# Blank rows of the expert regions: counted copies at the end, or fixed lots during the attention

### What is the reference?

```python
x = x + tanh(g_xattn[0]) * attention(layernorm(x), ctx_1024, ctx_1024, Wq, ..., bo)   # 8 batches of 256 tokens
h = layernorm(x)                                     # T = 2048 tokens of 256 numbers
weights, selected = sparsemixer(h @ router_w.T)      # the two chosen experts of a token
for e in range(8):
    hid = silu(h @ w_gate[e].T) * (h @ w_up[e].T)
    out = out + dense_w[:, e:e + 1] * (hid @ w_down[e].T)
x = x + tanh(g_ffn[0]) * out
```

### What does the change do?

SP lays blank rows in all eight regions during the attention, in eight lots of 256 rows of each region and a tail of 128 rows. Lots 0 to 2 are issued in body 1, lot b + 1 in body b from 2 to 6, the tail in body 6, each behind the transfers of the values. A scatter waits for the lots. The eight copies at counted addresses, the two instructions of VectorE that make these addresses, and the waits for the copies are gone.

```diff
+    regions = xs[0:E * REGION, :].rearrange("(e p) r -> e p r", e=E)
...
-        def pad_regions(eng, experts):
-
-            eng.wait_ge(pad_done, 1)
-            for e in experts:
-                row = eng.value_load(pad[0:1, e:e + 1], min_val=0, max_val=ROWS - P)
-                eng.dma_start(xs[bass.ds(row, P), :], blanks[e * P:(e + 1) * P, :]).then_inc(padded, 16)
...
+            def lay_blanks(lot):
+                if isinstance(lot, int) and lot < 3:
+                    sp.wait_ge(blank_out, 16)
+                else:
+                    sp.wait_ge(blanked, 32 * lot)
+                apart(sp, passed)
+                for half in range(2):
+                    sp.dma_start(regions[4 * half:4 * half + 4, bass.ds(lot * S, S), :],
+                                 blanks.rearrange("(e p) r -> e p r", p=S)).then_inc(blanked, 16)
...
                     values_in(b + 1)
+                if isinstance(b, int) and b == 1:
+                    for lot in range(3):
+                        lay_blanks(lot)
+                if not isinstance(b, int) or 2 <= b <= B - 2:
+                    lay_blanks(b + 1)
+                if isinstance(b, int) and b == B - 2:
+                    sp.dma_start(regions[:, T:REGION, :], blanks.rearrange("(e p) r -> e p r", p=P)).then_inc(blanked, 16)
...
-            pad_regions(sp, range(0, E, 2))
...
             sp.wait_ge(scattered, 64 * B)
-            sp.wait_ge(padded, 16 * E)
...
-            pad_regions(act, range(1, E, 2))
...
-            nc.vector.tensor_copy(cnt[:, :], p_count)
-            step(nc.vector.tensor_tensor(pad_f[:, :], p_count[0:1, :], cst[0:1, C_REGION:C_REGION + E], ALU.add))
-            nc.vector.tensor_copy(pad[:, :], pad_f[:, :]).then_inc(pad_done, 1)
+            step(nc.vector.tensor_copy(cnt[:, :], p_count))
...
             def scatter(b, choices=range(TOPK), tiles=range(TT)):
                 pool.wait_ge(place_done, b + 1)
                 pool.wait_ge(xn2_copied, b + 1)
+                pool.wait_ge(blanked, 32 * (b + 3) if not isinstance(b, int) or b < B - 3 else 32 * B + 16)
```

More of the change, by code:

```diff
@@ L175, in flamingo_block @@
         cnt = sb("cnt", [P, E])
-        pad_f = sb("pad_f", [1, E])
-        pad = sb("pad", [1, E], I32)
         tab = sb("tab", [1, 4 * TILES])
@@ L287, in flamingo_block @@
             "route_step", "member_done", "rank_done", "place_step", "place_done", "scattered"))
-        zero_done, blank_done, blank_out, spare_out, cnt_done, pad_done, padded = (sem(n) for n in (
-            "zero_done", "blank_done", "blank_out", "spare_out", "cnt_done", "pad_done", "padded"))
+        zero_done, blank_done, blank_out, spare_out, cnt_done, blanked = (sem(n) for n in (
+            "zero_done", "blank_done", "blank_out", "spare_out", "cnt_done", "blanked"))
         tab_step, tab_done = sem("tab_step"), sem("tab_done")
```

### What did one profiled run look like?

How to read it: one execution, slowest core, us unless ns; L and a number is a source line. 1 busy time by engine, 2 the same in 40 slices (tenths; PEclk the granted TensorE clock), 3 DMA queues, 4 the chain that set the end, 5 groups by cost and what they waited for, 6 DMA issues and landing times.

```text
span 547.2 us, 18935 instructions
## 1 busy us (share of the span) xinstructions
PE 485.4 (89%) x6772; PEld 425.1 (78%) x6773; DVE 392.7 (72%) x1341; ACT 268.8 (49%) x816; POOL 174.6 (32%) x145
## 2 busy tenths in 40 slices
PE   1977999899999999999997623999999999999991
PEld 1956889789888898898886622788888888888881
DVE  5764768868787787787868675897667667666661
ACT  3655265464463654737536452444544554454440
POOL 3443022252261431614507050223322332332232
PEclk9998999989999999999998955999999999999997
DMA  8559267263551633625429972133223323332321
GB/s 292 191 174 280 73 191 237 90 192 73 170 170 58 216 77 136 184 64 176 100 80 365 415 264 86 30 58 60 50 47 58 55 50 49 58 49 47 58 37 21
DMA packets 38496, 69.47 MB, mean 127 GB/s; under 512 B 4656, under 2 KB 22832, under 8 KB 36912
## 3 DMA queue, kind: packets, MB, share of 16 engines
q1 hardware_dynamic: 31168, 58.95, 34.4%
q0 software_dynamic: 7152, 9.34, 10.0%
q10 hardware_dynamic: 128, 0.53, 0.4%
HBM read 38.62 MB, written 22.86 MB: 112 GB/s over the span
## 4 chain that ended last, share of the span: by engine, by line
PE 78%; DVE 9%; issue 5%; ACT 3%; DMA 2%; POOL 1%; SPq 1%; POOLq 0%; DVEq 0%; ACTq 0%
PE pj L815 20%; PE pj L605 16%; PE po L844 10%; PE pj L596 8%; PE pj L715 5%; PE ps L632 5%; PE po L651 5%; PE ps L836 4%; PE ps L807 2%; DVE soft L1099 2%; PE pj L691 1%; ACT soft L894 1%; PE pj L615 1%; DMA expert_rows<-blank_rows 1%; DVE toks L1069 1%
## 5 line engine op out<-in xcount | busy, mean ns | idle before, releaser
L815 PE MATMUL pj<-gu,xg_t 128*128 x468 | 127.5, 410 | 1.1 <-DVE xg_t L1436 1.1
L1570 POOL DMA_INDIRECT out<-y,w_out x39 | 61.0, 1564 | 152.5 <-DVE y L1423 136.1
L894 ACT ACTIVATE soft<-soft,s_min 128x64 f32<-128x64 f32 x256 | 85.4, 336 | 44.3 <-DVE s_min L1099 44.3
L815 PEld LDWEIGHTS pj<-gu,xg_t 128*128 128x128 f32 x468 | 83.5, 192 | 15.2 <-issue 1.5
L1023 ACT ACTIVATE hid_t<-ps 128x512 fp32r<-128x512 f32 x39 | 23.4, 599 | 94.5 <-PE ps L836 94.5
L1431 DVE TENSOR_TENSOR w_down<-w_d,w_down 128x1024 fp32r<-128x1024 f32 x39 | 47.8, 1226 | 27.6 <-ACT w_down L1009 27.6
L844 PEld LDWEIGHTS po<-w_down,hid_t 128*128 128x128 f32 x468 | 61.2, 191 | 4.6 <-DVE hid_t L1441 1.6
L1500 POOL TENSOR_TENSOR soft<-soft,s_inv 128x512 f32<-128x512 f32 x32 | 34.7, 1084 | 90.3 <-DVE s_inv L1106 90.1
L844 PE MATMUL po<-w_down,hid_t 128*128 128x256 f32 x468 | 62.2, 283 | 1.4 <-DVE hid_t L1441 1.4
L1099 DVE CUSTOM_DVE_ANT_0 soft<-ps,cst 128x64 f32<-128x64 f32 x256 | 39.7, 220 | 19.0 <-PE ps L632 18.7
L605 PE MATMUL pj<-xln_t,w_qkv 128*128 128x256 f32 x384 | 51.5, 292 | 1.8 <-DVE xln_t L1157 1.5
(11 more groups left out here) (147 smaller groups left out, 753.8 us busy)
## 6 DMA issues: line engine op xcount, KB each, us to landing
k_n<-k_n SPq DMA_DIRECT2D x64, 128.0 KB, 2.3
values_by_token<-by_turns SPq DMA_DIRECT2D x16, 512.0 KB, 2.6
gu<-in_wgu SPq DMA_DIRECT2D x8, 1024.0 KB, 10.9
xg<-expert_rows SPq DMA_DIRECT2D x39, 129.0 KB, 2.0
w_d<-in_wd SPq DMA_DIRECT2D x8, 512.0 KB, 9.8
toks<-in_x_perm SPq DMA_DIRECT2D x8, 256.0 KB
cx<-in_ctx_t SPq DMA_DIRECT2D x8, 256.0 KB, 4.6
toks<-in_x SPq DMA_DIRECT2D x8, 256.0 KB
```

Of the source, the lines that this page charges most:

```text
L815: mm = nc.tensor.matmul(out[:, :], xg_t[:, slot, xpart, c * P:(c + 1) * P], gu[:, bass.ds(col + (wpart * WGU + at + c * F), F)], start=(k ...
L894: ins = nc.scalar.activation(soft[:, n, k, :], soft[:, n, k, :], ACT.Exp, bias=s_min[:, n, k:k + 1], scale=-1.0, accum_out=s_sum[:, n, k:k ...
L1570: pool.indirect_dma_start(out_rows, bass.IndirectOffsetOnAxis(ap=w_out[:, out, 1:2].bitcast(I32), axis=0), y[:, out % 2, :], None, compute ...
```

### How fast was the old version?

| what | value |
|---|---|
| time, median of 3 runs | 549.12 us (549.03 to 550.98) |
| profiled execution | 549.04 us |
| its span | 547.2 us |
| busy PE, DVE, ACT, POOL | 485.4, 392.7, 268.8, 174.6 us |
| moved by the transfer engines | 69.47 MB, mean 127 GB/s |
| stretch 300 to 334 us | PE 14.08 us busy, granted clock 0.70 |

### What happened to the run time?

The edit cost 30.2% of the run time.

The changed kernel takes 714.73 us, the kernel before 549.08 us in runs on the same chip: 1.3016 times as long, 95% interval 1.2968 to 1.3065. The forecast was 564 us, 8 in 10 between 551 and 582. The direction held; the loss was eleven times the one forecast (166 us instead of 15).

What follows compares the result with a forecast made beforehand. The prediction took a chain of transfers to bound the kernel where the change removes work. It summed 549 - 2.6 (end) + 9 (first lots) + 4 (later lots) + 5 (last lot and tail) to about 564 us, 8 in 10 between 551 and 582.

Steps and rivals of the forecast that it cites:

- The direction: Whole kernel: slower than 549 us, at 564 us; chance 0.82 of slower by over 0.5%.
- the rate of the copies: Blank copies in the attention: about 320 GB/s if the transfer engines are full, from earlier copies at 48% and 154 GB/s.
- the first three lots: Attention: 6.3 MB queued behind the values' read at 107.28 take about 20 us, to roughly 129; some 9 us lost.
- The later lots: Attention: each 2.1 MB takes about 7 us and the latency; after slack, about 1 us a batch over four batches.
- the last one with the tail: End of the attention: the last lot with the 3.1 MB tail takes 10 us and delays the last batch by about 5.
- the slack of GpSimd: Later scatters in the attention: slack takes most of each wait, leaving about 1 us a batch over four batches.
- The copies at the counted addresses: Start of the experts: without them the first tile's split starts at 334.13 instead of 336.68, giving back about 2.6 us.
- the place of the first wait: Attention: the scatter at 114.66 waits for all three lots; the softmax piece at 119.70 moves to about 134.
- The other outcome that the prediction named: Transfers well above 320 GB/s, GpSimd's slack swallows every wait: 546.4 us; chance 0.07 of faster by over 0.5%.

### Why was the prediction wrong?

**The main cause.** The new copies, all but the last, have four pieces in their outermost dimension, one for each of four regions, and run on four of the 16 transfer engines: between 136 and 160 us, with nothing else running, the share of the transfer engines was 0.25 at 110 GB/s, with four packets under way at a time. With copies cut into 8 pieces it was 0.52 at 217 GB/s, into 16 pieces 1.00 at 328 GB/s, and the time fell from 714.7 to 647.3 and 608.5 us with the same bytes and waits (8 pieces: one run). The form of the copies costs 106 of the 166 us. The Trainium skill has this under "DMA: Bandwidth & Descriptors", section "Why a DMA increments its semaphore by 16 and not by 1": the number of engines is the largest one up to 16 that divides the sizes of the slowest dimension larger than 1 on both sides. The three shares agree with it.

**The step that failed: the rate of the copies.** The prediction put them at 320 GB/s, from the copies at the end of the kernel before (48% of the transfer engines busy at 154 GB/s), and so the first three lots at 20 us and their end at 129. They ran at 110 GB/s and took some 64 us, and the scatter behind them came at 172.31. The later lots, put at 7 us each, held their scatters for 20 to 23 us, and the last one with the tail, put at 10, for 29. The rate had been read from copies of one contiguous piece of 128 rows; it was carried over to copies of another form, and the access pattern in the diff was not looked at for how many pieces it offers.

**The step that failed second: the slack of GpSimd.** The later lots were to cost about 1 us a batch, as slack was to take most of each wait. The only reader that the prediction timed was TensorE, which wants the softmax piece 6.6 us after it began (119.70 to 126.29 in the kernel before). That was the wrong reader. VectorE transposes the piece first, 1.8 us after it was ready, and all that VectorE does next stands behind. Its line in the kernel before, then the scatter and the transpose of a body with copies cut in 16 (start us, us, engine, line, operation, idle before and what ended it):

```profile
122.57 0.70 DVE L1113 STREAM_TRANSPOSE soft_t<-soft 128x512 f32<-128x512 f32 x1
...
178.13 1.05 POOL L1523 DMA_INDIRECT expert_rows<-toks,place  x1 [7.46 <-DMA expert_rows<-blank_rows]
184.10 0.71 DVE L1123 STREAM_TRANSPOSE soft_t<-soft 128x512 f32<-128x512 f32 x1 [5.98 <-POOL soft L1508]
```

A wait of 7.46 us left VectorE idle for 5.98 us, and the next body's scatter came 42.8 us later (178.13 to 220.91) against 35.0 before (150.39 to 185.41). So even at about the rate that the prediction took, 328 GB/s, the waits were 20.3 us, four times some 7.4 and 13.6, and 59.4 us were lost instead of 15. With copies of 4, 8 and 16 pieces and 172.4, 100.4 and 63.5 us of such waits the loss was 165.7, 98.2 and 59.4 us: little but the 2.7 us gained at the end comes off.

**The price of the traffic was left out.** The prediction reckoned with the wait of GpSimd alone. (Its 17.9 and 3.1 MB are 18.0 and 3.2 by the shapes, which changes nothing.) Without any wait, with the copies laid into a tensor that nothing reads, the kernel still took 669.7 us with narrow copies and 572.9 with wide ones. With narrow copies the scatter itself landed late: issued by 247.03 us, its landing reached VectorE at 263.38, while the copies kept a quarter of the engines busy. Of its 128 packets of rows 101 moved before 248.4 us; the last 27, and 16 of the 64 packets of 4 bytes that go with them, came in eight groups, one about every 1.7 us, between the copies' packets of 1.65 us. The records don't name the engine of a packet, but these counts fit the scatter's share on the four engines of the copies, which gets its turn only between their long packets. So the waits of GpSimd, which looked like the whole cause in the profile (172.4 us), are in good part the place where it shows: lowering the count of copies that each scatter waits for took away five of the six and only 28 us of the time (686.2 us, one run), since VectorE then waited for the scatters to land. With wide copies the longest wait of VectorE for a landing was 9.3 us, behind the first three lots; where the rest of their 23.8 us goes was not taken apart.

**What held.** The copies at the counted addresses were on the path to the first expert, and the six weight halves on VectorE took over behind them: 2.6 us were forecast, 2.7 measured (14.64 us from the counts to the first product before, 11.91 after). The direction held, and the place of the first wait. The other outcome that the prediction named, transfers well above 320 GB/s and slack for every wait, did not come: 110 GB/s were measured, and 328 with 16 pieces.

**The sum as measured:** 106.3 us for copies on four engines instead of 16 (714.73 - 608.45), 38.3 us for the wait with wide copies (608.45 - 572.88, and 2.7 us since the kernel without the wait still has the copies at the end), 23.8 us for the traffic of wide copies (572.88 - 549.08), less 2.7 us at the end: 165.7 us. These are differences of medians, and the second and third are split to about 1 us only: in the kernel without the wait the end itself took 1.1 us longer than before (15.72 us from the counts to the first product, against 14.64).

### What carries over to other kernels?

Before a rate is carried over to a new copy, count the pieces of its outermost dimension on both sides; a quarter of the transfer engines busy while copies are waiting was the sign of too few here, and another order of the dimensions mended it without a byte less. A narrow copy held up more than those who wait for it, so price it once without the wait, laid aside into a tensor that nothing reads. And measure slack to the next reader in any engine's order, not to TensorE.

### What did the runs show of the hardware?

A transfer on GpSimd's queue did not land for 16 us while another queue's copies kept only a quarter of the engines busy (share 0.24 at 99 GB/s): the free engines didn't help it. Its last 27 packets of 4128 bytes moved in eight groups, one about every 1.7 us, between the copies' packets of 44,032 bytes, which took 1.65 us each. And the issue of a transfer itself can take long: the first key move behind six narrow copies kept SyncE for 40.27 us at its issue, in the run with the copies laid aside 42.50 us, and 0.84 us, with 5.97 us for the second, where the copies had 16 pieces.
